# Query position tables kept as differences: one g and one score matmul a step, zero bias rows left out

## What was changed

The query position table is stored twice, as differences from its first and from its last entry, instead of once as it is. What is subtracted goes into the g table, where the constant ends were already. So one g vector (HI or LO, by the query block) serves all 512 keys, and a score is one matmul of 512 columns. The g table has half its rows, and its stage half its units. In some chunks of the query bias, rows are zero by construction; their weights and their additions are left out. The tile TT with the query tables is 1028 columns wide instead of 512, and so is its copy on GpSimd once a head.

```diff
+TTW = TAB + 512
-GN = 2 * H * 2 * NF
+GN = 2 * H * NF
...
+                src = pbank[0:48, 5 + m, 0:NR]
+                step(dve.tensor_copy(ends[:, m, 2:3], src[:, 0:1]))
+                step(dve.tensor_copy(ends[:, m, 3:4], src[:, NR - 1:NR]))
+                for v in range(2):
+                    query = TB[:, m, KT + v * TAB:KT + (v + 1) * TAB]
+                    step(dve.tensor_scalar(query[:, 130:130 + NR], src, ends[:, m, 2 + v:3 + v], None, ALU.subtract))
+                    step(dve.tensor_copy(query[:, 0:130], query[:, 130:131].to_broadcast([48, 130])))
+                    step(dve.tensor_copy(query[:, 385:TAB], query[:, 384:385].to_broadcast([48, TAB - 385])))
...
-    UNITS = 2 * B // GB
+    UNITS = B // GB
...
-                    at = (0 if i < IB // 2 else 192) + 96 * (k % 2)
+                    at = 0 if i < IB // 2 else 96
                     mm = pe.matmul(gps[:, k, i], GS[0:KF, at:at + 96],
                                    FX[0:KF, :].rearrange("k (b i p) -> k b i p", b=B, i=IB)[
-                                       :, bass.ds(g * (U // 2 * GB) + k // 2 * GB, GB), i, :], start=True, stop=True)
+                                       :, bass.ds(g * (U * GB) + k * GB, GB), i, :], start=True, stop=True)
...
-        TS = sb("TS", [KF, 512], BF16)
-        gB = sb("gB", [KF, 2, 2, B * P], BF16)
+        TS = sb("TS", [KF, TTW], BF16)
+        gB = sb("gB", [KF, 2, B * P], BF16)
...
+        def rows(pair, chunk):
+
+            r, o, n = chunk
+            if (pair, r) == (1, 0):
+                return slice(0, P * (o + 16 > 64) or 64 * (o + 16 > 32) or 32)
+            return slice(64 if (pair, r) == (0, 2) and o >= 64 else 0, P)
+
...
-                at = query_bias_at(pair, chunk)
-                dve.tensor_tensor(at, bias_bank(chunk), at, ALU.add).then_inc(s_biased, 1)
+                at, live = query_bias_at(pair, chunk), rows(pair, chunk)
+                dve.tensor_tensor(at[live], bias_bank(chunk)[live], at[live], ALU.add).then_inc(s_biased, 1)
...
-                out = bias_bank((r, o, n))
+                live = rows(pair, (r, o, n))
+                out = bias_bank((r, o, n))[live]
...
-                    w = 256 - ((r - 1) * P + o + 2 * g)
-                    mm = pe.matmul(out[:, :, :, 2 * g:2 * g + 2], TT[:, w:w + P],
+                    w = pair * TAB + 256 - ((r - 1) * P + o + 2 * g)
+                    mm = pe.matmul(out[:, :, :, 2 * g:2 * g + 2], TT[:, w + live.start:w + live.stop],
...
-                near = beside(ib)
-                close = LO_NEAR if ib < IB // 2 else HI_NEAR
-                runs = [(close, near[0], near[-1] + 1), (HI, 0, near[0]), (LO, near[-1] + 1, IB)]
-                for t, j0, j1 in runs:
-                    if j0 < j1:
-                        slot = t - (LO_NEAR if ib < IB // 2 else HI)
-                        mm = pe.matmul(SC[:, bank(s), j0 * P:j1 * P], gB[:, ib % 2, slot, b * P:(b + 1) * P],
-                                       FX[0:KF, b * S + j0 * P:b * S + j1 * P], start=(t == close), stop=True,
-                                       skip_group_check=True)
+                mm = pe.matmul(SC[:, bank(s), :], gB[:, ib % 2, b * P:(b + 1) * P], FX[0:KF, b * S:(b + 1) * S],
+                               start=True, stop=True, skip_group_check=True)
```

More of the change, by code:

```diff
@@ L42 @@
 EPS_LN, EPS_L2 = 1e-5, 1e-6
-HI, HI_NEAR, LO_NEAR, LO = range(4)
+HI, LO = range(2)
 GROUPS = ((0, 0, 3), (1, 24, 2), (2, 40, 1))
@@ L316, in embed_block @@
         LQ = sb("LQ", [96, KC, 2, NF])
[L317 to L320, removed]
+        TB = sb("TB", [48, KC, KT + 2 * TAB])
+        TR = sb("TR", [48, KC, 2 * TAB])
+        TP_ = sb("TP", [48, 3, KC, KT + 2 * TAB], BF16)
+        ends = sb("ends", [48, KC, 4])
         zero = sb("zero", [P, P])
@@ L475, in _ @@
+            for k, t in enumerate((LO, HI)):
+                step(dve.tensor_copy(GW[:, k * 96:(k + 1) * 96].rearrange("p (h f) -> p h f", h=H),
+                                     pbank[0:NF, 0, 0:192].rearrange("p (h t f) -> p h t f", h=H, t=2)[:, :, t, :]))
             step(dve.tensor_copy(WO[0:H * NF, :], pbank[0:H * NF, 1, 0:D]))
-            for src, rest, parts, name in ((TB[:], TR, TP_, "tables"), (GW[:], GR, GP, "gparts")):
+            for src, rest, parts, name in ((TB[:, :, 0:KT], TR[:, :, 0:KT], TP_[:, :, :, 0:KT], None),
+                                            (TB[:, :, KT:], TR[:], TP_[:, :, :, KT:], "tables"),
+                                            (GW[:], GR[:], GP[:], "gparts")):
@@ L478, in _ @@
                 step(dve.tensor_copy(parts[:, 0], src))
[L479 to L482, removed]
+                step(dve.tensor_tensor(rest, src, parts[:, 0], ALU.subtract))
+                step(dve.tensor_copy(parts[:, 1], rest))
+                step(dve.tensor_tensor(rest, rest, parts[:, 1], ALU.subtract))
@@ L485, in _ @@
+                step(dve.tensor_copy(parts[:, 2], rest), name)
             n = [0]
@@ L688, in _ @@
             for m in range(KC):
-                for t, e, near in ((HI, 0, False), (HI_NEAR, 0, True), (LO_NEAR, 1, True), (LO, 1, False)):
-                    out = pbank[0:NF, 0, 0:384].rearrange("p (h t f) -> p h t f", h=H, t=4)[
+                for t in (HI, LO):
+                    out = pbank[0:NF, 0, 0:192].rearrange("p (h t f) -> p h t f", h=H, t=2)[
                         :, m * HC:(m + 1) * HC, t, :]
-                    pe.matmul(out, WT[:, 0, m, :], KB[:, m, :, e, :], start=True, stop=near,
+                    pe.matmul(out, WT[:, 0, m, :], KB[:, m, :, t, :], start=True, stop=False,
                               skip_group_check=True)
-                    if not near:
-                        pe.matmul(out, LQ[:, m, e, :], WB[:, 1, m], start=False, stop=True,
-                                  skip_group_check=True)
+                    pe.matmul(out, LQ[:, m, t, :], WB[:, 1, m], start=False, stop=True,
+                              skip_group_check=True)
             for c in range(KC):
@@ L749, in load_query_tables @@
             at = u * NPR * NF + r0
-            sp.dma_start(tile[at:at + n * NF], dram["tabD"][bass.ds(h * NF, NF), part, 1 - u:513 - u].rearrange(
-                "f (a c) -> f a c", a=1).to_broadcast([NF, n, 512])).then_inc(done, 16)
+            sp.dma_start(tile[at:at + n * NF], dram["tabD"][bass.ds(h * NF, NF), part, 1 - u:1 - u + TTW].rearrange(
+                "f (a c) -> f a c", a=1).to_broadcast([NF, n, TTW])).then_inc(done, 16)
 def load_key_tables(sp, dram, keep):
@@ L836, in store @@
             def store(u, k, g):
-                rows = dram["gD"].rearrange("s i h c t b p -> (h c t) s i (b p)")[(k % 2) * 96:(k % 2 + 1) * 96]
+                rows = dram["gD"].rearrange("s i h c b p -> (h c) s i (b p)")
                 for part in range(3):
@@ L845, in store @@
                     sp.sem_inc(s_go, 1)
-                    sp.dma_start(rows[:, part, :, bass.ds(g * (U // 2 * GB * P) + k // 2 * GB * P, GB * P)],
+                    sp.dma_start(rows[:, part, :, bass.ds(g * (U * GB * P) + k * GB * P, GB * P)],
                                  parts[:, k, part]).then_inc(s_st[k], 16)
@@ L1000, in load_g @@
                         at = u * NPR * NF + r0
-                        sp.dma_start(gB[at:at + n * NF, ib % 2].rearrange("r t n -> r (t n)"),
-                                     dram["gD"][part, ib, h].rearrange("c (a t) b p -> c a (t b p)", a=1
-                                     ).to_broadcast([NF, n, 2 * B * P])).then_inc(s_g[ib % 2], 16)
+                        sp.dma_start(gB[at:at + n * NF, ib % 2],
+                                     dram["gD"][part, ib, h].rearrange("c (a b) p -> c a (b p)", a=1
+                                     ).to_broadcast([NF, n, B * P])).then_inc(s_g[ib % 2], 16)
             def write_key_bias(g):
@@ L1936, in build @@
             embed_block(nc, dram, keep)
-            keep["TT"] = ctx.enter_context(nc.sbuf_tensor("TT", [KF, 512], BF16))
+            keep["TT"] = ctx.enter_context(nc.sbuf_tensor("TT", [KF, TTW], BF16))
             keep["TK"] = ctx.enter_context(nc.sbuf_tensor("TK", [KF, H, KT], BF16))
@@ L1991 @@
     scratch = {
-        "tabD": ((H + 1) * NF, 3, TAB, BF16),
+        "tabD": ((H + 1) * NF, 3, 2 * TAB, BF16),
         "tabK": (3, NF, H, KT, BF16),
@@ L1995 @@
         "gmD": (NF, NF, F32),
-        "gD": (3, IB, H, NF, 2, B, P, BF16),
+        "gD": (3, IB, H, NF, B, P, BF16),
         "otD": (H, NF, B, S, F32),
```

## The program it belongs to

```python
pos = jnp.arange(Sx)
ids = jnp.clip(pos[:, None] - pos[None, :], -(MAX_LEN - 1), MAX_LEN - 1) + (MAX_LEN - 1)
pos_k = (rel_table @ Wpk + bpk)[ids].reshape(Sx, Sx, H, D)
pos_q = (rel_table @ Wpq + bpq)[ids].reshape(Sx, Sx, H, D)
scores = jnp.einsum('bhid,bhjd->bhij', q, k)
scores = scores + jnp.einsum('bhid,ijhd->bhij', q, pos_k)
scores = scores + jnp.einsum('ijhd,bhjd->bhij', pos_q, k)
scores = scores / math.sqrt(D * 3.0)
attn = jax.nn.softmax(scores, axis=-1)
out = jnp.einsum('bhij,bhjd->bhid', attn, v)
```

## The kernel as it stood

| | us |
|---|---|
| median of 3 runs | 1631.22 (1628.71 to 1632.6) |
| profiled execution, its own time | 1631.26 |
| its span | 1629.4 |
| PE busy | 1322.4 (81%) |
| VectorE busy | 1138.0 (70%) |
| ScalarE busy | 855.6 (53%) |
| GpSimd busy | 994.7 (61%) |
| GpSimd subtraction L1126 | 768 of 1040 ns, 382.1 idle before them |
| VectorE bias addition L1217 | 480 of 692 ns |
| HBM read, written | 174.01 MB, 150.51 MB |

### Profiler output for the unedited kernel

The page is one execution under the profiler, slowest core; times in us unless marked ns, Lnnn a source line. Parts: engine busy times, 40 slices in busy tenths (PEclk is TensorE's granted clock), DMA queues, the critical chain, the costliest instruction groups (busy, mean ns, idle before and its releaser), DMA issues. The chain is left out here.

```text
span 1629.4 us, 50456 instructions
## 1 busy us (share of the span) xinstructions
PE 1322.4 (81%) x17148; PEld 1042.5 (64%) x17148; DVE 1138.0 (70%) x2756; ACT 855.6 (53%) x1684; POOL 994.7 (61%) x1014
## 2 busy tenths in 40 slices
PE   5100533489999999999999999999999999959677
PEld 3000311267878888787878878787887877747446
DVE  1779764367777777777777777777777777735663
ACT  0110353156666767666676766666676764422331
POOL 7868132057777677777767777777767776740640
PEclk9999855579999999999999999999999999975685
DMA  3400078989898988989898898989898983112004
GB/s 91 98 4 0 8 196 266 340 245 281 229 297 242 277 260 258 296 236 287 251 285 250 263 277 243 290 244 296 243 274 258 271 276 86 44 42 63 9 1 156
DMA packets 276410, 327.18 MB, mean 201 GB/s; under 512 B 28108, under 2 KB 270604, under 8 KB 271502
## 3 DMA queue, kind: packets, MB, share of 16 engines
q1 hardware_dynamic: 274194, 323.49, 66.7%
q0 software_dynamic: 2048, 1.18, 0.5%
HBM read 174.01 MB, written 150.51 MB: 199 GB/s over the span
## 5 line engine op out<-in xcount | busy, mean ns | idle before, releaser
L1126 POOL TENSOR_TENSOR X<-X,mx 128x512 f32<-128x512 f32 x768 | 793.6, 1040 | 382.1 <-DVE mx L1255 381.6
L1193 ACT ACTIVATE PT<-TU 128x512 f32<-128x512 f32 x768 | 459.0, 598 | 89.4 <-PE TU L1316 64.1
L1316 PE MATMUL TU<-ident,X 128*128 128x128 f32 x3072 | 467.5, 275 | 6.1 <-POOL X L1126 5.4
L1187 ACT ACTIVATE UK<-UP 128x384 f32<-128x384 f32 (+1 forms) x688 | 301.2, 438 | 285.2 <-PE UP L1278 283.8
L1316 PEld LDWEIGHTS TU<-ident,X 128*128 128x128 f32 x3072 | 367.2, 141 | 28.6 <-POOL X L1126 13.7
L1217 DVE TENSOR_TENSOR XQ<-BI,XQ 128x512 f32<-128x512 f32 x480 | 332.0, 692 | 71.8 <-PE BI L1290 27.9
L1255 DVE CUSTOM_DVE_ANT_1 X<-SC,XQ 128x512 f32<-128x512 f32 x384 | 263.0, 686 | 111.0 <-PE SC L1307 101.4
L1255 DVE CUSTOM_DVE_ANT_0 X<-SC,XQ 128x512 f32<-128x512 f32 x384 | 260.5, 685 | 93.4 <-PE SC L1307 89.5
L1290 PE MATMUL BI<-FX,TT 96*128 96x64 bf16 (+1 forms) x4608 | 302.2, 220 | 28.5 <-DVE XQ L1217 23.6
L1307 PE MATMUL SC<-FX,gB 96*128 96x256 bf16 (+2 forms) x1536 | 304.4, 279 | 4.0 <-DMA gB<-gD_scratch 3.9
L1290 PEld LDWEIGHTS BI<-FX,TT 96*128 96x128 bf16 x4608 | 239.4, 107 | 103.2 <-DVE XQ L1217 101.2
(11 more groups left out here) (212 smaller groups left out, 856.3 us busy)
## 6 DMA issues: line engine op xcount, KB each, us to landing
ubD_scratch<-UK SPq DMA_DIRECT2D x192, 384.0 KB, 5.9
XQ<-ubD_scratch SPq DMA_DIRECT2D x192, 384.0 KB, 5.8
ubD_scratch<-UK SPq DMA_DIRECT2D x192, 256.0 KB, 5.1
XQ<-ubD_scratch SPq DMA_DIRECT2D x192, 256.0 KB, 4.6
gB<-gD_scratch SPq DMA_DIRECT2D x96, 192.0 KB
gB<-gD_scratch SPq DMA_DIRECT2D x96, 128.0 KB
gD_scratch<-gparts SPq DMA_DIRECT2D x48, 192.0 KB, 2.9
gB<-gD_scratch SPq DMA_DIRECT2D x96, 64.0 KB
```

What stands on the lines that cost most here:

```text
L1126: pool.tensor_tensor(X[:, s % XR, :], X[:, s % XR, :], mx[:, s % XR:s % XR + 1].to_broadcast([P, S]), ALU.subtract).then_inc(s_sh, 1)
L1187: act.activation(UK[:, v // UG % UR, v % UG, cols], UP[:, cols], ACT.Copy).then_inc(s_uc, 1)
L1193: act.activation(PT[:, u % PR, :], TU[:, u % TB_, :], ACT.Exp, scale=SCALE).then_inc(s_ex, 1)
L1316: mm = pe.transpose(TU[:, u % TB_, jb * P:(jb + 1) * P], X[:, u % XR, jb * P:(jb + 1) * P], ident[:])
```

## Timing with the edit

Change in run time: -0.64%.

| | before | after |
|---|---|---|
| median, us | 1631.91 (1628.71 to 1633.75, 4 runs) | 1620.76 (1619.93 to 1622.82, 4 runs) |
| ratio | | 0.9936 (0.9917 to 0.9955) |
| span of the profiled execution, us | 1629.4 | 1621.0 |

The kernel became 11 us faster by the medians; 37 us were forecast. The two spans differ by 8.4 us, as the profiled execution after was the slowest of its four. Windows cut at the events that bound the stages (the first g load, the first score matmul, the last one) show where the time went. First the kernel before, then the kernel after; columns as in the earlier trace rows.

A forecast was written before the change was run, and what follows sets the result against it. It took the g stage (DMA busy 0.85) and attention (PE's own streaming) as the bounds where the change acts. 1631.2 - 22 - 2.6 - 12 = 1594.6 us; predicted 1595 us, 8 times in 10 between 1578 and 1606.

The forecast's parts named there:

- Fewer weight columns do not shorten the bias matmuls; the trim is worth zero.: Attention, query bias: eight bias matmuls take 0.44 us whatever their weight columns, and DVE's addition ignores partitions; both trims priced at zero.
- PE is busy 1041 of 1055 us, so its own streaming sets the step.: Attention, 345 to 1400 us: PE is busy 1041.34 of 1055 us at full clock, so its streaming sets the step.
- The merged score matmul saves 0.015 us a step, 12 us.: Attention scores: one 512-column matmul should take 0.22 us against the pair's 0.24; 0.015 us over 768 steps, 12 us.
- GpSimd's idle time takes the wider copy.: Table copy on GpSimd, once a head: 0.6 us more per head, of which GpSimd's idle time takes nearly all.
- The outcome named as the strongest one on the other side: Merge gains nothing, copy stalls over 2 us a head, g stage hands its wait on: 1634 us; slower given 0.02.
- Halved g loads take bytes off a DMA that PE is not kept waiting by.: Attention: g loads halve, but PE is not kept waiting by that DMA; no saving was counted for it.
- Half of 32 units at 1.4 us, 22 us.: g stage, 211 to 256 us: units fall from 32 to 16 at 1.4 us each, saving about 22 us.
- Half of the first g loads, 2.6 us.: Stage from 256 to 345 us, DMA busy 0.93: halving its first two g loads saves 0.8 MB, 2.6 us.
- The additional table work on VectorE hides in its wait for the angles.: Early table work: some 5.6 us added on VectorE, hidden in its 9.37 us wait for the gathered angles.

## Looking back

### Why the prediction was right or wrong

The direction was right, the size was not: 1595 us (1578 to 1606) was forecast, 1620.76 us was measured. **The main cause is that the g stage gave 16.8 us and attention took 8.0 us back, where 12 us of gain had been forecast for it.** The forecast gain was 36.6 us, the two traces differ by 8.4 us; of the 28 us between, attention has 20, the g stage 5 and the stage of the first key biases 2.5. Attention's loss has two parts that were both priced at zero. They are told here by the time of one of the twelve heads, the median of the second to the tenth: 92.96 us before the change and 94.02 us after. With all 128 weight columns put back in the bias matmuls it fell from 94.02 to 93.40 us (7.4 us in twelve heads), and with the widened table copy cut to half it fell to 93.60 us (0.42 us in each of eleven copies, 4.6 us). That is 12.0 us, of which 8.0 us remained. What took 4 us off is read from the traces and was not tested: the merged matmul, about 1 us; mainly the first head, which fell from 94.98 to 93.60 us; and the last, from 79.3 to 78.5 us.

- *"Fewer weight columns do not shorten the bias matmuls; the trim is worth zero."* The first half held: the starts of eight matmuls lie as far apart with 32 or 64 columns as with 128, and VectorE's addition took 0.69 us with 64 rows as with 128. The second half failed: a run of trimmed matmuls begins 0.09 us later after the transposes (0.53 instead of 0.44 us) and holds the next matmul of 128 columns back by 0.10 us more (0.545 to 0.56 instead of 0.447). With 127, 112 and 96 columns nothing of this showed beyond 0.03 us. The measurements fit a switch of TensorE between a wide and a narrow arrangement, paid on the way in and out. The Trainium skill, "TensorEngine Tiling (Array Packing)", section "Key Properties", says: "Changing tiling mode (not just tile) drains the TensorE"; by that rule the cost depends on the switch and not on the number of matmuls, and the trace agrees: the gap is at both ends of the run and none within it, and the value sums, 32 matmuls with 32 weight columns, begin 0.53 us after the transposes too, before the change as after it. No run changed the number of matmuls in a trimmed run, so the mechanism itself is inferred.
- *"PE is busy 1041 of 1055 us, so its own streaming sets the step."* In 26 of the 40 steps of a head in which a chunk of the query bias is made it did not. There the loop of one PSUM bank, PE's run of bias matmuls, VectorE's addition, and the next run, set the step, mostly 1.41 us. With half of the addition left out these steps fell mostly to 1.28 and 1.23 us, and the head from 93.40 to 89.08 us, both with 128 weight columns. The other 14 steps kept their length. A busy share of 99% hid the loop because pipelined matmuls are drawn to their ends; the trace before the change did show it, where PE's weight loads for the bias waited in attention 300 times, 71.3 us in all, until an addition had ended.
- *"The merged score matmul saves 0.015 us a step, 12 us."* It is worth 0.08 us a head: with the score split in two again the period was 94.10 instead of 94.02 us. The step that failed is the subtraction: 0.24 us for the pair in a bias step was set against twice the 0.11 us of a neighbour with 256 columns. One matmul of 512 columns at that place takes 0.234 us as well. The wait on VectorE is not the reason, as with that wait shortened the split cost 0.12 us a head.
- *"GpSimd's idle time takes the wider copy."* It was 0.43 us longer (0.61 to 1.04; 0.6 was forecast), and all of it appeared in one of the 64 steps of a head, the 37th, 1.96 to 2.39 us, in which PE waits for GpSimd's subtraction. GpSimd idles 385.5 us over the kernel, but at this place the steps carry no bias chunk and follow each other in 0.77 us, faster than the 1.04 us of its subtraction, so it had just then no idle time. The outcome named as the strongest one on the other side had this stall and the worthless merge in it, but the stall at over 2 us a head instead of 0.42.
- *"Halved g loads take bytes off a DMA that PE is not kept waiting by."* PE's score matmuls did wait for g loads in the kernel before, four times and 3.9 us in all (1.5 us in the first head, 0.4 in the eighth, 2.0 where the last head begins), and never after. In the first head this fits the gain. Where the last head begins nothing was gained, as the eleventh head rose from 94.24 to 95.71 us all the same.
- *"Half of 32 units at 1.4 us, 22 us."* The mechanism was right and the size off: the stage had 16 units and lost 8, and a unit less is worth 2.1 us and not 2.8, because 8 to 9 us of the stage were a wait for the first stores that stayed as it was.
- *"Half of the first g loads, 2.6 us."* The stage is as long as before, 76.0 and 75.9 us. DMA stayed busy (0.98 and 1.00) at fewer GB/s (320 and 308). Why was not tried. With the score split in two again and with the copy cut to half, which leave this stage alone, it took 76.4 and 77.5 us, so a gain of 2.6 us is neither shown nor ruled out.
- *"The additional table work on VectorE hides in its wait for the angles."* That held: the stages up to the first table load end at 200.53 us before and 200.75 us after.

### What to carry to other kernels

Leaving out rows that are zero pays only if it shortens the instruction that counts. Fewer weight columns did not shorten a run of small matmuls here, and 64 or fewer of them between matmuls of 128 cost about 0.2 us a run where PE was not waiting, and less where it was; 96 or more cost at most 0.03 us. Before pricing a saving on an engine that is 99% busy, take the period of a step apart by starts of instructions and look for a loop through a single buffer; and look for an engine's idle time at the very place where work is added to it, not in its total.

### What the runs showed of the hardware that was not expected

- Eight bf16 matmuls of 64 columns took 0.45 us to the next matmul with 128, 127 or 96 weight columns, 0.47 with 112, 0.56 with 64, 0.54 with 32.
- The Trainium skill, "TensorE: Matmul & The Clock Gate", section "Weight-path perf modes — Fast Weight Load (FWL) and DoubleRow", states that the fast load is on when the number of weights is 128 and the input is not FP32. The trace fits it in the loads alone: one took 106 ns on average with 128 columns and 140 with 127. It cost nothing here, as eight matmuls started as close together.
- One matmul of 512 columns and two of 256 held PE equally long, 0.234 and 0.236 us to the start of the next.
- VectorE's cast of 64 elements a partition took 0.20 us at L1252, but 1.45 us at L1248, where it started during GpSimd's copy and ended with GpSimd's next instruction (745.32 and 745.28 us). With the copy cut to half it took 1.02 us and ended again with that instruction. In the last head, with GpSimd idle, the cast at L1248 took 0.20 us too. The Trainium skill, "SBUF — State Buffer", section "SBUF: two separate sides", describes a port pair that VectorE and GpSimd share and that one holds for a whole instruction; the trace agrees in that the cast ended only with a GpSimd instruction. Why it stood behind two of them is open. PE did not wait for it.
